# A routed vision block: rings of 12 row buffers, base sums before the expert steps, rows turned two steps at a time

**Trace summary.** The page is one execution under the profiler, slowest core; times in us unless marked ns, Lnnn a source line. Parts: engine busy times, 40 slices in busy tenths (PEclk is TensorE's granted clock), DMA queues, the critical chain, the costliest instruction groups (busy, mean ns, idle before and its releaser), DMA issues. The chain is left out here.

```text
span 511.1 us, 12576 instructions
## 1 busy us (share of the span) xinstructions
PE 333.5 (65%) x4129; PEld 233.8 (46%) x4129; DVE 302.8 (59%) x898; ACT 208.6 (41%) x758; POOL 286.3 (56%) x333
## 2 busy tenths in 40 slices
PE   3999699999964151411100397878787887885772
PEld 2666367777732030210000275656665665664441
DVE  0343456666637969879100676777787777774431
ACT  1343455555533150510000155656565565654330
POOL 5076674444300077477777855556665666565772
PEclk9999999999975555555555579999999999999555
DMA  8800039777300011012792112322232323220771
GB/s 323 283 12 3 4 103 324 208 210 211 118 0 0 0 49 52 32 53 63 203 188 78 37 46 69 77 74 77 72 89 63 79 76 77 70 56 16 215 213 46
DMA packets 41482, 50.73 MB, mean 99 GB/s; under 512 B 10797, under 2 KB 31186, under 8 KB 41424
## 3 DMA queue, kind: packets, MB, share of 16 engines
q1 hardware_dynamic: 33040, 39.12, 26.7%
q0 software_dynamic: 5824, 9.80, 6.1%
q10 hardware_dynamic: 2560, 1.07, 1.2%
HBM read 36.67 MB, written 15.36 MB: 102 GB/s over the span
## 5 line engine op out<-in xcount | busy, mean ns | idle before, releaser
L584 POOL DMA_INDIRECT y_dram<-arena x106 | 106.0, 1000 | 70.6 <-ACT arena L707 44.5
L1148 DVE COPY arena<-w 128x514 f32 x212 | 93.5, 483 | 59.9 <-issue 38.4
L697 ACT ACTIVATE arena<-bank,arena 128x64 f32<-128x64 f32 x318 | 76.6, 311 | 127.8 <-PE bank L887 125.1
L880 PE MATMUL bank<-ident,arena 128*128 128x128 f32 x106 | 35.7, 337 | 71.0 <-DMA arena<-x_dram 70.2
L887 PE MATMUL bank<-arena 128*64 128x64 f32 x1696 | 74.7, 232 | 2.6 <-DVE arena L1152 2.5
L547 POOL DMA_INDIRECT x_dram<-arena x48 | 46.3, 965 | 42.7 <-DVE arena L1102 28.4
L887 PEld LDWEIGHTS bank<-arena 128*64 128x64 f32 x1696 | 59.9, 141 | 16.3 <-DVE arena L1152 3.6
L899 PE MATMUL bank<-arena 128*64 128x128 f32 x848 | 66.0, 277 | 0.4 <-ACT arena L697 0.4
L510 POOL TENSOR_TENSOR arena<-arena,wp 128x592 f32<-128x592 f32 x32 | 38.1, 1193 | 35.6 <-PE bank L806 35.5
L880 PEld LDWEIGHTS bank<-ident,arena 128*128 128x128 f32 x106 | 15.0, 141 | 93.2 <-issue 47.1
L899 PEld LDWEIGHTS bank<-arena 128*64 128x64 f32 x848 | 45.8, 140 | 0.6 <-ACT arena L697 0.6
(11 more groups left out here) (171 smaller groups left out, 602.3 us busy)
## 6 DMA issues: line engine op xcount, KB each, us to landing
w<-w_in SPq DMA_DIRECT2D x32, 514.0 KB, 4.4
w<-patches_in SPq DMA_DIRECT2D x8, 864.0 KB, 6.0
arena<-x_dram SPq DMA_DIRECT2D x212, 32.5 KB
arena<-y_dram SPq DMA_DIRECT2D x18, 256.0 KB, 3.2
y_dram<-arena POOLq DMA_INDIRECT x106
out<-arena SPq DMA_DIRECT2D x18, 64.0 KB, 2.1
x_dram<-fill SPq DMA_DIRECT2D x33, 32.5 KB, 5.3
x_dram<-fill ACTq DMA_DIRECT2D x32, 32.5 KB
```

What stands on the lines that cost most here:

```text
L584: g.indirect_dma_start(y_dram, bass.IndirectOffsetOnAxis(xg[:, slot, D:D + 1].bitcast(I32), 0), y_sb[:, slot], None, bounds_check=PICKED - ...
L697: last = s.activation(hidT[:, k % 2, half, x * HALF:(x + 1) * HALF], bank[2 + k % 2][:, col:col + HALF], ACT.Relu, bias=w_now[:, k % 3, x, ...
L880: t.transpose(bank[j % 2][:, 0:P], xg[:, j % RING, 0:D], ident[:, :]).then_inc(S["x_turned"], 1)
L1148: v.tensor_copy(w_now[:, j % 3, x], w[:, ds(e[x] * W_COLS, W_COLS)])
```

**Starting point.**

| | before |
|---|---|
| time, median of 3 runs | 514.57 us (512.25 to 516.53) |
| the profiled execution: time, span | 513.08 us, 511.1 us |
| PE, PEld busy | 333.5 us, 233.8 us |
| DVE, ACT, POOL busy | 302.8, 208.6, 286.3 us |
| HBM traffic over the span | 36.67 MB read, 15.36 MB written, 102 GB/s |
| chain that ended last | DMA 15%, SPq 8%, PE 8%, issue 7%, POOL 3%, ACT 3% |

**Task.**

```python
def ffn(x, g1, g2, W1, b1, W2, b2):               # after the second layer norm; G = E = 8, d = 128
    xt = x.reshape(-1, d)                          # 64 images x 37 tokens = 2368 rows
    v1, i1 = top_k(xt @ g1, 2)
    c1 = sum(one_hot(i1, G) * softmax(v1)[..., None], axis=1)
    v2, i2 = top_k(einsum('td,gde->tge', xt, g2), 2)
    c2 = sum(one_hot(i2, E) * softmax(v2)[..., None], axis=2)
    h = relu(einsum('td,gedh->tgeh', xt, W1) + b1)
    y = einsum('tgeh,gehd->tged', h, W2) + b2
    return einsum('tgd,tg->td', einsum('tged,tge->tgd', y, c2), c1)

h = concatenate([cls_tok, patches(x) @ w.T + b], axis=1)
h = h + attention(layernorm(h))
h = h + ffn(layernorm(h), ...)
```

**Patch.** Five things change. The rings `xg` and `y_sb` have 12 buffers in place of 8, and `y_got` 6 in place of 4. SyncE writes all the filler rows, ahead of the load of the last four weight pieces; ScalarE writes none. `c_all` is made on VectorE rather than GpSimd, and the base sums (ScalarE, TensorE, VectorE) come right behind it, ahead of the expert steps, and are added into `h_tok`. TensorE turns the rows of steps j and j + 1, then runs the layers of steps j - 1 and j; the turned rows have three buffers. At the end VectorE adds the two pairs of each token's rows, GpSimd the two sums, and VectorE adds that to `h_tok`, from which SyncE stores.

In the diff, code that only moves (ScalarE's expert function, unchanged, now behind its biases) and most of what is taken out is left out; the lines taken out are in the listing above.

```diff
-RING = 8
+RING = 12
...
-GOT = 4
+GOT = 6
...
         xg = at([P, RING, ROW])
-        xgT = at([P, 2, P])
+        xgT = at([P, 3, P])
         w_now = at([P, 3, 2, W_COLS])
         hidT = at([P, 2, 2, P])
         y_sb = at([P, RING, D])
-        c_part = at([P, TILES, 2, NE])
-        c_prod = at([P, TILES, NG, NE])
+
+        used[0] = free_after_routing
+        c_now = at([P, 2, 2, EXPERTS])
+        cT = at([EXPERTS, 2, P])
+        flat_logits = logits.rearrange("p i e -> p (i e)")
+        c_tmp = flat_logits[:, 0:TILES * 2 * NE].rearrange("p (i a e) -> p i a e", a=2, e=NE)
+        c_prod = flat_logits[:, 0:TILES * EXPERTS].rearrange("p (i g e) -> p i g e", g=NG, e=NE)
 
         used[0] = used_c
...
-        c_now = at([P, 2, 2, EXPERTS])
-        cT = at([EXPERTS, 2, P])
-        acc = at([P, 2, D])
...
-        def fill_rows(eng, e0, e1):
+        def fill_rows(eng):
...
+            sp.wait_ge(S["counts_known"], 1)
+            fill_rows(sp)
+
+
             sp.wait_ge(dispatched[1], 16 * sent(1))
             for p in range(late, PAIRS):
                 load_w(p)
-
-
-            sp.wait_ge(S["counts_known"], 1)
-            fill_rows(sp, 0, EXPERTS // 2)
 
...
-                sp.dma_start(rows[i * P:i * P + n], acc[0:n, i % 2]).then_inc(out_stored[i % 2], 16)
+                sp.dma_start(rows[i * P:i * P + n], h_tok[0:n, i]).then_inc(out_stored[i % 2], 16)
...
-            g.tensor_tensor(c_part, oh2[0], sh2[0].to_broadcast([P, TILES, 2, NE]), ALU.mult)
-            link(g.tensor_tensor(c_tmp, oh2[1], sh2[1].to_broadcast([P, TILES, 2, NE]), ALU.mult))
...
-            g.tensor_tensor(call, call, c_prod, ALU.add).then_inc(S["c_ready"], 1)
...
             for i in range(TILES):
-                pool.wait_ge(y_loaded[i % GOT], 16 * (i // GOT + 1))
+                n = P if i < TILES - 1 else LAST
+                pool.wait_ge(S["pair_added"], i + 1)
                 if i >= 2:
                     pool.wait_ge(S["acc_done"], i - 1)
-                n = P if i < TILES - 1 else LAST
-                g.tensor_tensor(y_pair[0:n, i % 2], y_got[0:n, i % GOT, 0:2], y_got[0:n, i % GOT, 2:4], ALU.add
-                                ).then_inc(S["pair_added"], 1)
-                pool.wait_ge(S["pair_added"], i + 1)
                 g.tensor_tensor(y_sum[0:n, i % 2], y_pair[0:n, i % 2, 0], y_pair[0:n, i % 2, 1], ALU.add
                                 ).then_inc(S["sum_added"], 1)
 
...
-            act.wait_ge(S["counts_known"], 1)
-            fill_rows(act, EXPERTS // 2, EXPERTS)
-            act.wait_ge(S["tiles_known"], 1)
...
-            for r in range(RING):
-                act.wait_ge(y_scattered[r], 16 * scatters_to(r))
...
-            def expert(j):
-                n = EXPERT_TILES
...
-            for j in range(EXPERT_TILES + 2):
-                expert(j)
...
+            pe.wait_ge(S["base_done"], TILES)
+
+            def turn(j):
+                if j >= 2:
+                    pe.wait_ge(S["x_ready"], j - 1)
+                pe.wait_ge(x_got[j % RING], 32 * (j // RING + 1))
+                t.transpose(bank[j % 2][:, 0:P], xg[:, j % RING, 0:D], ident[:, :]).then_inc(S["x_turned"], 1)
+
+            def first_layer(k):
+                pe.wait_ge(S["x_ready"], k + 1)
+                for x, half in ((0, 0), (0, 1), (1, 0), (1, 1)):
+                    out_, col = (bank[6 + k % 2], 0) if x and half else (bank[2 + k % 2], (half * 2 + x) * HALF)
+                    for c in range(2):
+                        last = t.matmul(out_[c * HALF:(c + 1) * HALF, col:col + HALF],
+                                        w_now[:, k % 3, x, half * P + c * HALF:half * P + (c + 1) * HALF],
+                                        xgT[:, k % 3, x * HALF:(x + 1) * HALF], start=True, stop=True)
+                last.then_inc(S["hidden_mm"], 1)
+
+            def second_layer(k):
+                pe.wait_ge(S["relu_done"], k + 1)
+                pe.wait_ge(S["last_relu"], k + 1)
+                if k >= 2:
+                    pe.wait_ge(S["y_done"], k - 1)
+                for half in range(2):
+                    for x in range(2):
+                        last = t.matmul(bank[4 + k % 2][x * HALF:(x + 1) * HALF, 0:D],
+                                        hidT[:, k % 2, half, x * HALF:(x + 1) * HALF],
+                                        w_now[:, k % 3, x, W1_COLS + half * D:W1_COLS + (half + 1) * D],
+                                        start=(half == 0), stop=(half == 1))
+                last.then_inc(S["y_mm"], 1)
+
+            for j in range(0, EXPERT_TILES + 2, 2):
+                if j < EXPERT_TILES:
+                    turn(j)
+                    turn(j + 1)
+                for k in (j - 1, j):
+                    if 0 <= k < EXPERT_TILES:
+                        first_layer(k)
+                    if 0 <= k - 1 < EXPERT_TILES:
+                        second_layer(k - 1)
 
...
+            sh2 = [share[:, 1, b, :].rearrange("p (i a) -> p i a", a=2).unsqueeze(3) for b in range(2)]
+            v.tensor_tensor(c_tmp, oh2[1], sh2[1].to_broadcast([P, TILES, 2, NE]), ALU.mult)
+            link(v.tensor_tensor(oh2[0], oh2[0], sh2[0].to_broadcast([P, TILES, 2, NE]), ALU.mult))
+            link(v.tensor_tensor(oh2[0], oh2[0], c_tmp, ALU.add))
+            for a in range(2):
+                sh1 = share[:, 0, a, 0:TILES].unsqueeze(2)
+                last = v.tensor_tensor(oh2[0][:, :, a], oh2[0][:, :, a], sh1.to_broadcast([P, TILES, NE]), ALU.mult)
+            link(last)
+            call = c_all.rearrange("p i (g e) -> p i g e", g=NG)
+            for a, out_ in ((0, call), (1, c_prod)):
+                last = v.tensor_tensor(out_, oh1[a].unsqueeze(3).to_broadcast([P, TILES, NG, NE]),
+                                       oh2[0][:, :, a].unsqueeze(2).to_broadcast([P, TILES, NG, NE]), ALU.mult)
+            link(last)
+            v.tensor_tensor(call, call, c_prod, ALU.add).then_inc(S["c_ready"], 1)
+            for i in range(TILES):
+                dve.wait_ge(S["b2_mm"], i + 1)
+                v.tensor_tensor(h_tok[:, i], bank[2 + i % 2][:, 0:D], h_tok[:, i], ALU.add).then_inc(S["base_done"], 1)
...
                     dve.wait_ge(S["x_turned"], j + 1)
-                    if j >= 2:
-                        dve.wait_ge(S["hidden_mm"], j - 1)
-                    v.tensor_copy(xgT[:, j % 2], bank[j % 2][:, 0:P]).then_inc(S["x_ready"], 1)
+                    if j >= 3:
+                        dve.wait_ge(S["hidden_mm"], j - 2)
+                    v.tensor_copy(xgT[:, j % 3], bank[j % 2][:, 0:P]).then_inc(S["x_ready"], 1)
...
-            for i in range(TILES):
-                r = i % 2
-                n = P if i < TILES - 1 else LAST
-                dve.wait_ge(S["b2_mm"], i + 1)
-                if i >= 2:
-                    dve.wait_ge(out_stored[r], 16 * (i // 2))
-                v.tensor_tensor(acc[:, r], bank[2 + r][:, 0:D], h_tok[:, i], ALU.add).then_inc(S["base_done"], 1)
-                dve.wait_ge(S["base_done"], i + 1)
-                dve.wait_ge(S["sum_added"], i + 1)
-                v.tensor_tensor(acc[0:n, r], acc[0:n, r], y_sum[0:n, r], ALU.add).then_inc(S["acc_done"], 1)
+            for i in range(TILES + 1):
+                if i < TILES:
+                    n = P if i < TILES - 1 else LAST
+                    dve.wait_ge(y_loaded[i % GOT], 16 * (i // GOT + 1))
+                    if i >= 2:
+                        dve.wait_ge(S["sum_added"], i - 1)
+                    v.tensor_tensor(y_pair[0:n, i % 2], y_got[0:n, i % GOT, 0:2], y_got[0:n, i % GOT, 2:4], ALU.add
+                                    ).then_inc(S["pair_added"], 1)
+                if i >= 1:
+                    k = i - 1
+                    n = P if k < TILES - 1 else LAST
+                    dve.wait_ge(S["sum_added"], k + 1)
+                    v.tensor_tensor(h_tok[0:n, k], h_tok[0:n, k], y_sum[0:n, k % 2], ALU.add).then_inc(S["acc_done"], 1)
 
 
 def kernel(x, cls_tok, L0_tok_w, L0_tok_b, L0_attn_Wq, L0_attn_Wk, L0_attn_Wv, L0_attn_Wb, L0_attn_mixing, L0_attn_Wd,
```

More of the change, by code:

```diff
@@ L94, in build @@
 def build(nc, patches, small, w_dram, b2_dram, out):
-    assert HALVES <= 2 * P and QUAD * 2 == GROUP and GROUPS_OF_IMAGES % 2 == 0
+    assert EXPERT_TILES % 2 == 0 and HALVES <= 2 * P and QUAD * 2 == GROUP and GROUPS_OF_IMAGES % 2 == 0
     assert len(BATCHES) == 4 and LARGEST * PICKS * ROW <= LATE * W_COLS and LATE * PAIRS % EXPERTS == 0
@@ L209, in build @@
         xnT2 = at([P, 2, P])
+        free_after_routing = used[0]
         prod = at([P, LARGEST, NG, NE])
@@ L314, in numbers @@
             return v
-        def fill_rows(eng, e0, e1):
-            for e in range(e0, e1):
-                if (e - e0) % AT_ONCE == 0:
+        def fill_rows(eng):
+            for e in range(EXPERTS):
+                if e % AT_ONCE == 0:
                     first = numbers(eng, fill_base, e, AT_ONCE, FILL - HALF)
```

(27 more changed lines are left out.)

**Forecast.** The prediction took the ring of 8 to bound the expert steps and TensorE's bias chain the tail. Sum: 514.6 - 16 - 2.5 - 7 + 7.5 = 496.5 us, 8 times in 10 between 487 and 508.

**Outcome.** Change in run time: -3.2%.

The changed kernel takes 496.73 us (median of 4 runs, 496.52 to 498.14), against 513.41 us for the kernel before in the 4 runs taken with it (510.51 to 516.53). The ratio is 0.968, 95% interval 0.9616 to 0.9743.

A forecast was written before the change was run, and what follows sets the result against it.

The forecast's parts named there:

- the largest term: Expert steps: from 1.63 to 1.47 us a step, saving about 16 us over some 98 steps.
- the first steps: First expert steps: no longer sharing the chip with GpSimd's weight sums saves another 2.5 us.
- the tail: End of kernel: without TensorE's bias chain, 1.5 us a tile, DMA remains at about 1.15; saves about 7 us.
- the start: Before the first turn: all 64 fillers through SyncE move it from 286.4 to about 294 us, 7.5 us lost.
- The ring: Expert steps: the ring of 8 makes loads wait for scatters; with 12, SyncE's issue limits, estimated at 1.45 us a step.

**Why the prediction was right, and which of its terms were off.**

**The outcome.** The kernel was forecast at 496.5 us and takes 496.73. Two parts of the change make the gain. With rings of 8 and one turn at a time, so that only the early base sums, the new order of the fillers, and the new tail were left of the change, it took 505.07 us against 512.8 before: 7.7 us. In its trace that is 8.9 us won in the tail and 4.5 over the first eight steps, less 6.5 lost in front of the first turn. With rings of 12 on top it took 495.71 us: another 9.4 us. Rings of 12 in the kernel before, without the rest, were not run. Turning two steps' rows in a row gave nothing on top of that (496.73). The gain forecast was 18 us; the medians differ by 16.7 us and the two profiled spans by 14.7, while single runs of the kernel before lie between 509.5 and 516.5 us. That the sum came out so near is luck: the largest term, 16 us for the expert steps, was nearly twice what was measured (8.6), and the first steps (5.0 us won for 2.5), the tail (9.0 for 7) and the start (6.4 us lost for 7.5) were each better than forecast.

**The ring, right in kind, too large in size.** The prediction said that the ring of 8 holds the loads back, and that with 12 SyncE's issue is the next limit. Both hold. Between 320 and 440 us the changed kernel's chain of waits is SyncE's own instructions alone, and SyncE waits for no scatter. When ScalarE issued the loads of 15 of the 106 steps, the kernel fell to 488.09 us and the chain went over to TensorE. What was off is the size of one term: the step was put at 1.47 us in place of 1.63, which was to save 16 us over 98 steps; from the ninth turn to the last the changed kernel saves 8.6 us. Between 304.9 and 439.7 us SyncE issues 169 loads, so one per 134.8 / 168 = 0.802 us and a step per 1.60 us. The forecast counted two regular loads and the row numbers, 1.45 us for SyncE. It left out the irregular issues: of the 175 from 305 to 445 us, 17 took between 0.67 and 1.79 us in place of 0.47. Their excess sums to 11.7 us over some 88 steps, 0.13 us a step, and 1.60 - 0.13 = 1.47 is close to what was counted. What holds those issues up no run here shows.

The trace of the kernel before could have told the size. SyncE's waits there, 330 to 450 us (waited for: us in total, times, longest us):

```profile
SPq L414 <- DMA y_dram<-arena: 4.5, 5, 1.6
SPq L311 <- DMA y_dram<-arena: 1.2, 2, 0.7
```

SyncE stood waiting for scatters for 5.7 of 120 us, in which it issued 144 loads, so 72 steps: 0.08 us a step, about 8 us over 98 steps, where 8.6 were won. The irregular issues were there as well: from 305 to 445 us 13 of 167 took 0.72 to 1.66 us, 8.5 us in excess, 0.10 us a step. With the 1.45 us counted, the two come to the old step of 1.63; the prediction put the whole difference down to the ring. The chain of waits invited that: from 380 to 420 us 28.1% of it were scatters on their way. But what the longer ring gave back is about the time in which SyncE stood idle for them.

The Trainium skill, "DMA: Bandwidth & Descriptors", section "Issuing engines are not separate DMA queues", says that starting DMAs from several engines saves only the sequencer's time, which is usually small beside the DMA. Here that time was the limit, and spreading it over two engines won 8.6 us.

**Turning in pairs was taken to be harmless, and is only with the longer ring.** With rings of 8, pairs took 525.35 us where single turns took 505.07. SyncE then waited 20.6 us in 120 for scatters to free a buffer, against 6.0 us with single turns: the reading, from the order of the code and not from a run of its own, is that a pair goes on only when both rows are in and so holds each buffer longer. With rings of 12 there is slack enough, and the order on TensorE does not matter, since SyncE paces the steps.

**The first steps, too small.** They were to win 2.5 us and won 5.0. Before, VectorE's copies of the first weights ran against GpSimd's sums. The timeline of the kernel before (start us, us, engine, line, operation):

```profile
286.31 4.70 POOL L575 TENSOR_TENSOR arena<-arena 128x1216 f32<-128x1216 f32 x2
...
287.10 4.19 DVE L1148 COPY arena<-w 128x514 f32 x2
```

and of the kernel after, where GpSimd is idle at that point:

```profile
293.42 0.77 DVE L1142 COPY arena<-w 128x514 f32 x2 [9.51 <-issue]
```

The same pair of copies takes 4.19 us beside GpSimd's sums and 0.77 us without; it ends 0.3 us behind them (291.29 and 291.01). The Trainium skill, "SBUF — State Buffer", section "Who interferes with whom", says that a VectorE copy in a two-port mode and a GpSimd operation lock each other out of a shared pair of ports for a whole instruction; these rows agree, though no row names the mode of the copies.

TensorE's granted clock differs too. At the first turn it was 0.50 (1.2 GHz) in both kernels, and it went to 1.00 (2.4 GHz) at 300.2 us before and at 299.8 us after. So the first steps had 13.8 us at half clock before and 6.9 us after. What such a step costs shows before: 2.31 us between the turns at 296.70 and 299.01 us, 1.31 us between those at 300.83 and 302.14. In all eight traces of this case the clock rose between 298.2 and 300.3 us, wherever the first turn lay from 286.3 to 293.5 us; so a part of the 5.0 us comes only from the later start, which cost 6.4. How the 5.0 us divide was not tried.

**The start, nearly right.** All fillers through SyncE were to move the first turn by 7.5 us, and it moved by 6.4: 64 fillers took 46.4 us in place of the 48 forecast, 0.72 us each.

**The tail, the right direction and an incomplete reason.** The prediction said that TensorE's bias chain paces the tail at 1.5 us a tile and that with it gone the DMA remains, full at 290 GB/s, for 7 us. The tail won 9.0 us, from 39.4 to 30.35, at 323 GB/s. But taking the chain out is not enough: with the whole change and four buffers the tail took 37.4 us, the DMA at 228 GB/s, the final sums one per 1.36 us. Six buffers alone, in the kernel before, gave 39.1 us, one sum per 1.48 us. Only both together give one per 0.98 us. The forecast took the DMA's share as if it would rise by itself; here it rose only with six loads in flight. Two more moves were in every run without the chain and were not tried alone: VectorE makes the first sums of a tile in place of GpSimd, and the stores leave from `h_tok` and not from two buffers that have to come free. The first may count too: GpSimd's two sums of a tile took 0.72 and 0.45 us before, 1.17 us together, which is more than 0.98.

**What was not forecast.** From the last turn to the first load of the tail the changed kernel takes 8.9 us, before 7.5. With single turns it is 7.7 us with rings of 12 (458.36 to 466.04) and 7.5 with rings of 8, so the 1.4 us go with the turning in pairs.

**What to carry to other kernels.**

When a ring's wait disappears from the chain, the next limit can be the engine that issues its loads. Take the worth of a longer ring from the time in which that engine stands idle for a buffer (5.7 of 120 us here), and not from the share of the chain that the landings take. Sum that engine's instructions per step, look at the longest of them and not only at the median, and try moving a part of the issue to an engine with slack. A transfer behind a slow chain may need two things removed before it runs full, as here: the chain, and the small number of buffers that was enough for it. And a change of order that costs nothing with spare buffers can cost much without; test the parts of a bundle one by one, in both settings.

**What the runs showed of the hardware.**

A load of 64 rows at an address from a register keeps SyncE 0.65 us, 0.47 of it in the DMA instruction, for only 32.5 KB: in the expert steps the issuer was full while the DMA engines were busy for a share of 0.29. About one such issue in ten (17 of 175, and 13 of 167 in the kernel before) takes 0.67 to 1.79 us, for a reason that the profile does not give. Loads of 256 KB with stores of 64 KB between them filled the DMA engines with six buffers (a share of 1.00, 323 GB/s) and not with four (0.83, 228 GB/s). And TensorE's granted clock was 0.50 all through the old tail, where it was busy with the base sums for 11.54 of the 15 us from 475 to 490.
